# Rows of x0 stored by small transfers instead of transposes, in a recommendation tower on one core

**Profile.** How to read it: one execution, slowest core, us unless ns; L and a number is a source line. 1 busy time by engine, 2 the same in 40 slices (tenths; PEclk the granted TensorE clock), 3 DMA queues, 4 the chain that set the end, 5 groups by cost and what they waited for, 6 DMA issues and landing times.

```text
span 1333.1 us, 22862 instructions
## 1 busy us (share of the span) xinstructions
PE 1276.0 (96%) x6430; PEld 1041.9 (78%) x6430; DVE 1005.4 (75%) x2962; ACT 950.7 (71%) x3106; POOL 947.0 (71%) x988
## 2 busy tenths in 40 slices
PE   2599999999999999999999999999999999999997
PEld 1477888888888888788888888888888888888776
DVE  2089888668896688968897688966898688867870
ACT  3167888667885788857886688857888578866881
POOL 7778888767886678957897679866889245544462
PEclk9699999999999999999999999999999999999998
DMA  6145566634664446653666346644466526653441
GB/s 234 37 107 130 111 133 149 127 78 99 144 145 91 96 98 147 132 117 67 137 144 127 79 99 144 146 88 99 98 146 134 115 61 137 143 124 77 92 86 33
DMA packets 68395, 151.70 MB, mean 114 GB/s; under 512 B 18360, under 2 KB 23744, under 8 KB 68012
## 3 DMA queue, kind: packets, MB, share of 16 engines
q0 software_dynamic: 28416, 86.47, 35.1%
q1 hardware_dynamic: 39540, 63.29, 16.5%
q10 hardware_dynamic: 312, 0.48, 0.1%
HBM read 10.22 MB, written 0.00 MB: 8 GB/s over the span
## 4 chain that ended last, share of the span: by engine, by line
PE 90%; ACT 4%; POOL 3%; issue 1%; DVE 1%; DMA 1%; SPq 0%; DVEq 0%; POOLq 0%
PE part L744 22%; PE part L748 21%; PE part L745 20%; PE ps_top L767 5%; PE ps_x L727 4%; PE ps_x L724 4%; PE ps_x L725 4%; PE ps_misc L758 3%; POOL gathered L306 3%; ACT terms L484 2%; PE ps_top L779 2%; ACT pair_sums L466 1%; PE ps_top L788 1%; PE ps_misc L695 1%; PE ps_misc L712 1%
## 5 line engine op out<-in xcount | busy, mean ns | idle before, releaser
L484 ACT ACTIVATE terms<-part,x_t 128x128 f32<-128x128 f32 x2560 | 702.1, 407 | 276.4 <-PE part L748 275.1
L630 DVE SCALAR_TENSOR_TENSOR terms<-part,x_t,terms 128x128 f32<-128x128 f32 x2304 | 643.7, 343 | 151.6 <-PE part L748 141.3
L744 PE MATMUL part<-w_hi,x_hi 128*128 128x512 f32 (+1 forms) x1280 | 512.4, 400 | 0.9 <-ACT x_hi L459 0.5
L748 PE MATMUL part<-w_hi,x_lo 128*128 128x512 f32 (+1 forms) x1280 | 498.2, 389 | 0.0
L745 PE MATMUL part<-w_lo,x_hi 128*128 128x512 f32 (+1 forms) x1280 | 497.7, 389 | 0.0
L306 POOL DMA_INDIRECT gathered<-in_tbl,ids x312 | 347.1, 1112 | 72.1 <-issue 55.1
L744 PEld LDWEIGHTS part<-w_hi,x_hi 128*128 128x128 f32 x1280 | 241.1, 188 | 60.9 <-DVE terms L630 12.0
L748 PEld LDWEIGHTS part<-w_hi,x_lo 128*128 128x128 f32 x1280 | 240.6, 188 | 51.2 <-DVE x_lo L607 0.3
L745 PEld LDWEIGHTS part<-w_lo,x_hi 128*128 128x128 f32 x1280 | 241.6, 189 | 45.6
L327 POOL TENSOR_TENSOR terms<-terms 128x640 f32<-128x640 f32 x128 | 200.1, 1574 | 48.3 <-DVE prods L594 38.8
L594 DVE TENSOR_TENSOR prods<-x_shifted,x 117x512 f32<-117x512 f32 (+1 forms) x224 | 159.9, 714 | 10.7 <-DMA x_shifted<-x 10.3
(11 more groups left out here) (61 smaller groups left out, 915.1 us busy)
## 6 DMA issues: line engine op xcount, KB each, us to landing
terms<-terms POOLq DMA_DIRECT2D x128, 640.0 KB, 6.2
x_shifted<-x SPq DMA_DIRECT2D x634, 78.0 KB
gathered<-in_tbl,ids POOLq DMA_INDIRECT x312, 2.4
x<-x SPq DMA_DIRECT2D x62, 78.0 KB
pair_sums<-in_w SPq DMA_DIRECT2D x1, 2496.0 KB, 9.7
w<-in_w SPq DMA_DIRECT2D x1, 2496.0 KB
wt<-in_wt SPq DMA_DIRECT2D x1, 768.0 KB
wt<-in_wt SPq DMA_DIRECT2D x1, 512.0 KB
```

The costliest lines, as they stand in the source:

```text
L484: ins = act.activation(terms[p][q][:, unit(i), :], part[:, k * H:(k + 1) * H], ACT.Copy, scale=x0_t[n % 2][:, 2 * p + q, j:j + 1])
L630: dve.scalar_tensor_tensor(out=total, in0=parts[group_of(n, p, c, q) % PARTS][:, k * H:(k + 1) * H], scalar=x0_t[n % 2][:, 2 * p + q, j:j ...
L744: pe.matmul(out, hi, w1_hi[:, f, :], start=True, stop=False)
L748: pe.matmul(out, lo, w1_hi[:, f, :], start=False, stop=True).then_inc(s_part, 1)
```

**Starting point.**

- time, median of 3 runs: 1335.48 us (1335.01 to 1335.82)
- the profiled execution's own time: 1334.93 us
- its span in the trace: 1333.1 us
- TensorE matmul (PE) busy: 1276.0 us, 96%
- VectorE (DVE) busy: 1005.4 us, 75%
- ScalarE (ACT) busy: 950.7 us, 71%
- GpSimd (POOL) busy: 947.0 us, 71%
- packets of the DMA queue of SP (q1): 39540, 63.29 MB, 16.5% of 16 engines
- packets of the DMA queue of GpSimd (q0): 28416, 86.47 MB, 35.1% of 16 engines

**Computes.**

```python
def _cin_layer(X0, Xi, W, b):
    H = W.shape[0]                                   # 128
    F0_, Fi = (X0.shape[1], Xi.shape[1])             # 39, and 39 or 128
    Wr = W.reshape(H, F0_, Fi)
    return jnp.einsum('hjk,bjd,bkd->bhd', Wr, X0, Xi) + b[None, :, None]

e = jnp.stack([tbl_0[ids[:, 0]], ..., tbl_38[ids[:, 38]]], axis=1)    # 1024 x 39 x 16
X0 = e; Xi = X0; res = []
for W, b in Ws:                                      # three layers
    Xi = _cin_layer(X0, Xi, W, b)
    res.append(Xi.sum(axis=2))
z = jnp.concatenate(res, axis=1)                     # 1024 x 384
h = jnp.concatenate([z, dense_ctx], axis=1)
h = jnp.maximum(h @ W_top1 + b_top1, 0.0)
h = jnp.maximum(h @ W_top2 + b_top2, 0.0)
y = h @ W_top3
```

**Change tried.** For every group behind the first, x0 is no longer made by transposes. SP stores each field's gathered column, 128 samples of 16 floats, into that field's row of x0 by one transfer of 128 pieces of 64 bytes, 39 transfers a group, placed five at a time ahead of the shifted loads in the second block and four at the start of the third. TensorE's 16 transposes and ScalarE's four copies of these groups are dropped, with their waits. The copies of x0 and the gathers two groups ahead wait for the stores instead. The first group stays as it was.

```diff
-SPREAD_AT = ({}, {11: 0, 14: 1}, {4: 2, 11: 3}, {})
+ROWS_AT = {(1 + i // 7, i % 7): range(5 * i, min(5 * i + 5, NF)) for i in range(8)}
...
+        s_x0rows = [sem(f"x0_rows{i}_stored") for i in range(2)]
...
+        def x0_rows_count(g):
+
+            return 16 * NF * ((g + 1) // 2)
+
...
             def copy_x0(m):
                 g, blk = divmod(m, BLOCKS)
-                sp.wait_ge(s_x0, ROUNDS * (g + 1))
+                if g == 0:
+                    sp.wait_ge(s_x0, ROUNDS)
+                else:
+                    sp.wait_ge(s_x0rows[g % 2], x0_rows_count(g))
...
+            def store_rows(g, fields):
+                sp.wait_ge(s_gathered[g % 2], 16 * NF * ((g + 1) // 2))
+                if g >= 2:
+                    sp.wait_ge(s_prods, CHUNKS0 * BLOCKS * (g - 1))
+                    sp.wait_ge(s_turned, BLOCKS * (g - 1))
+                for f in fields:
+                    sp.dma_start(x0[g % 2][f:f + 1, :].rearrange("o (b d) -> o b d", d=D),
+                                 gathered[g % 2][:, f, :]).then_inc(s_x0rows[g % 2], 16)
...
                 for i in range(CHUNKS0):
                     k = CHUNKS0 * (n + 1) + SLOTS + i
+                    if (blk, i) in ROWS_AT and g + 1 < GROUPS:
+                        store_rows(g + 1, ROWS_AT[blk, i])
                     if k % (CHUNKS0 * BLOCKS) == 0 and k < CHUNKS0 * NB:
                         copy_x0(k // CHUNKS0)
...
-                if g >= 2:
-                    pool.wait_ge(s_spread, ROUNDS * (g - 1))
+                if g == 2:
+                    pool.wait_ge(s_spread, ROUNDS)
+                elif g > 2:
+                    pool.wait_ge(s_x0rows[g % 2], x0_rows_count(g - 2))
...
-                    if s - 1 in SPREAD_AT[blk] and g + 1 < GROUPS:
-                        store_x0(g + 1, SPREAD_AT[blk][s - 1])
...
-                        if turning and blk == 2:
-                            pe.wait_ge(s_x0, ROUNDS * (g + 1) + 3)
...
-                    if s in SPREAD_AT[blk] and turning:
-                        if s == 4:
-                            pe.wait_ge(s_x0t, n + 2)
-                        else:
-                            pe.wait_ge(s_p2out, 2 * pair_count(n - 1, 0))
-                        spread_x0(g + 1, SPREAD_AT[blk][s])
...
-                        if turning and blk == 1:
-                            pe.wait_ge(s_x0, ROUNDS * (g + 1) + 2)
```

More of the change, by code:

```diff
@@ L417, in _, with store_x0 @@
         def _(act):
[L418 to L426, removed]
+            def store_x0(i):
+                act.wait_ge(s_spread, i + 1)
+                act.activation(x0[0][0:NF, :].rearrange("p (b d) -> p b d", d=D)[:, BLOCK:GROUP, i * ROUND:(i + 1) * ROUND],
+                               parts[i + 1][0:NF, :].rearrange("p (d b) -> p b d", d=ROUND)[:, BLOCK:GROUP, :],
                                ACT.Copy).then_inc(s_x0, 1)
@@ L544, in _ @@
                 if c < ROUNDS:
-                    store_x0(0, c)
+                    store_x0(c)
             store_x1(0)
@@ L683, in _, with spread_x0 @@
         def _(pe):
[L684 to L687, removed]
-                else:
[L689 to L692, removed]
+            def spread_x0(i):
+                pe.wait_ge(s_first[0], 16 * EARLY)
+                pe.wait_ge(s_first[1], 16 * (NF - EARLY))
                 for k in range(ROUND):
                     d = i * ROUND + k
-                    ins = pe.transpose(dst[0:NF, k * GROUP:(k + 1) * GROUP], gathered[g % 2][:, :, d], ident[:])
+                    ins = pe.transpose(parts[i + 1][0:NF, k * GROUP:(k + 1) * GROUP], gathered[0][:, :, d], ident[:])
                 ins.then_inc(s_spread, 1)
@@ L819, in _ @@
                         pe.wait_ge(s_x0first, 2)
-                    spread_x0(0, c)
+                    spread_x0(c)
                 layer0(0, c)
@@ L835, in _ @@
                         layer0(n + 1, LAYER0_AT[s])
-                    turning = blk in (1, 2) and g + 1 < GROUPS
                     if s == 2 and more:
```

**Estimate beforehand.** TensorE was taken to bound the kernel; dropping 28 sets of transposes at 0.44 us saves 12.3 us, with nothing charged for the stores: 1335.5 - 12.3 = 1323 us, range 1319 to 1352.

**Effect.** New time over old: 0.9958, so close to no change.

The changed kernel took 1330.01 us (median of 6 runs, 1328.98 to 1330.31) against 1335.43 us before, on the same chip: a ratio of 0.9958, 95% interval 0.9948 to 0.9968. It is faster, by 5.4 us where 12.3 us had been forecast, and the time lies inside the stated range.

The account below looks back on a forecast made before the run.

Parts of the forecast that it names:

- TensorE bounds the kernel and the transposes are worth 0.44 us a set: TensorE busy 1276.0 of 1333.1 us; four transposes take 0.44 us of chain a set, 28 sets giving 12.3 us.
- the last delayed load lands some 10 us ahead of its product and no stall follows: Second block of a group: SP's 45 us of transfers overload it only locally, with five chunks loaded ahead; no time charged.
- The forecast's mean of 38.5 us a block: Estimated block length, the span less its first and last stretch over 32 blocks, set against SP's 45 us of transfers.
- the rival: Stores hold SP's queue or DMA engines, busy with folds too, 1.3 us each; products stall, 1379 us; chance of slower 0.28.
- a store costs 0.79 us to issue: On SP's queue, each added store issues in about 0.79 us; 35 in a group's second block take 27 us.
- The strongest way to the other side: 128 pieces of 64 bytes hold SP's queue 1.3 us; loads 18 us later, 8 us stall a group, 1379 us; slower 0.28.

**Why the prediction was right in direction and wrong in size.**

**The main cause.** The change gains what the dropped transposes took, about 1.75 us a group or 12.3 us in seven, and loses 7.3 us in one place: in the first group SP falls behind with its transfers while GpSimd's folds hold the DMA engines, the shifted loads for the products come late, and TensorE stalls. The third block of that group takes 41.7 us where the same program takes 34.4 us once the stall is gone; 12.3 - 7.3 = 5.0 us, and 5.4 us was measured. With the transposes put back in that group alone the kernel gained 10.7 us, so the other six groups gain in full.

**That TensorE bounds the kernel and the transposes are worth 0.44 us a set: right.** Four transposes were forecast at 0.44 us on the chain, 28 sets at 12.3 us. The 26 blocks behind the first group's third, in which x0 is made for six groups, went from 1000.7 to 989.8 us, 10.9 us against 6 x 4 x 0.44 = 10.6 us. With the stall removed, by leaving out half the first group's stores or most of the folds' work in the first three blocks, the kernels took 13.2 and 13.9 us less than before, about the full forecast within their intervals.

**That the last delayed load lands some 10 us ahead of its product and no stall follows: wrong, and this is the step that failed.** It was reckoned for groups whose second block carries the former group's last layers. There it held: that block takes 49.5 us, and from 185 us on no product waited for a load, though SP waits for the gather in every group (49.1 us in seven waits, 7.7 at most). The second group's second block, between two starts:

```profile
L475 ACT ACTIVATE x_hi<-ps_x,bias x2: 740/744/747, 253.2 to 302.7; 128x512 fp32r<-128x512 f32 x2
```

The first group has no former group, its second block takes 34.4 us (108.3 to 142.7 us), and the stall of 7.3 us that follows was not in the sum. The forecast's mean of 38.5 us a block hid both lengths. I had said that only the groups behind the first have the longer block, and then did not charge the first one. The short block was not enough by itself: with small folds all 66 issues of SP fitted and nothing stalled. The forecast had put the folds' effect on SP's issues and loads at nothing in its sum, and left it to the rival.

**That a store costs 0.79 us to issue: too high for the quiet case, and wrong in kind.** The median was 0.60 us, less than a shifted load's 0.744 us. But while a fold's packets were moved an issue took 1.3 to 2.9 us, and no single price describes that. In the changed kernel 202 of the 216 issues of stores and shifted loads above 1 us overlap packets of the folds, and only 135 of the 691 shorter ones do (a count from the trace's packets; packets of folds are in flight for 552 of 1327.6 us). The queues from 117 to 124 us, while the two folds issued at 115.69 us are moved (packets, MB, share of the 16 engines):

```profile
q0 software_dynamic: 315, 1.32, 95.2%
q1 hardware_dynamic: 527, 0.03, 6.5%
```

The fold's queue has the 16 DMA engines for nearly all of the stretch, and SP's queue moves 0.03 MB in 7 us. Cutting the first blocks' folds to a tenth, with all 39 stores kept, shortened SP's run of issues from 57.1 to 47.4 us and removed the whole stall. The Trainium skill's "DMA: Bandwidth & Descriptors", in the section "SWDGE vs HWDGE vs iDMA", says that each DMA engine takes turns between the queues that feed it. This trace agrees as far as that both queues move packets during these folds, 315 and 527, but the engines' time is split very unevenly between them.

**Two parts make the backlog, and either one's removal ends it.** Storing 20 of the 39 rows in the first group (the others left at zero), with the folds at full size, gave a third block of 34.4 us; so did small folds with all 39 stores. Thus neither the number of stores nor the folds alone make the stall; the two together overfill the short block. A third part, the 5.1 us that SP stands waiting for the gather at the head of the stores, is smaller: without it the stores began 4.3 us sooner, but the third block only fell from 41.7 to 39.9 us, since the stores then met a fold earlier.

**The strongest way to the other side, that small pieces hold SP's queue for 1.3 us each: half right.** Issues of 1.3 us and more did come, but nearly all during folds, and the 64-byte pieces were not what held the engines. The packets of SP's queue rose from 39540 to 78852 and its share from 16.5% to 18.6%: 0.186 x 16 x 1327.6 less 0.165 x 16 x 1333.1 is about 432 us of engine time, 11 ns for each of 39312 packets and 2% of the 16 engines' time. By the byte the pieces were dear: the 2.26 MB added to that queue took 432 us, 5.2 bytes a ns, where its 63.29 MB before took 3519 us, 18 bytes a ns. The Trainium skill's "DMA: Bandwidth & Descriptors", under "Why small descriptors are slow (HBM only)", says that transfers from SBUF to SBUF do not suffer the penalty of small descriptors. The pieces here go from SBUF to SBUF and took 3.4 times as long a byte, so the measurement goes against that sentence. All the pieces were still there when small folds ended the stall, so their price was too small in sum to make it.

**What to carry to other kernels.**

Before you move work to a queue that runs in order, reckon the shortest block that the queue must fit into, the first and last rounds of the loop by themselves, and not the mean block. Price an issue both alone and while the largest other transfers are moved, since here the same store took 0.6 us or up to 2.9 us. When transfers that feed a tight chain stand behind others in one queue, count the issues ahead of them and not only their bytes. Here the 39 stores of a group cost SP 23 us at the quiet 0.60 us each, and their packets some 4 us of all 16 engines (an estimate: 39 x 144 packets of 11 ns, over 16).

**What the runs showed of the hardware.**

A transfer of 128 pieces of 64 bytes was issued faster (0.60 us) than one of 39 rows of 2 KB (0.744 us), though it has more pieces.

A stall cost more than its waits. TensorE's waits for VectorE's terms in the first group of the changed kernel add up to 4.9 us, 4.5 of them in the third block, but that block grew by 7.3 us against 34.4. Part of the rest is TensorE's clock. These are stretches of the changed kernel just after a wait of 1.8 us that ended at 160.2 us (busy time of each engine, then the granted clock, DMA share and GB/s):

```profile
160.00:165.00 5.00, 4.84 (x18) 3.44 (x19) 2.85 (x9) 1.65 (x5) 2.59 (x3) 0.66 0.29 58
165.00:170.00 5.00, 4.49 (x21) 3.51 (x19) 2.81 (x9) 2.79 (x10) 1.99 (x3) 1.00 0.27 56
...
160.90:164.30 3.40, 3.40 (x13) 2.21 (x13) 1.25 (x5) 0.58 (x2) 1.29 (x2) 0.50 0.31 59
```

The clock was granted at half, 1.2 instead of 2.4 GHz, for 3.4 us (160.9 to 164.3 us) and was back in full behind it; 3.4 us at half speed is 1.7 us of work lost. Some 1 us of the 7.3 stays unexplained. The clock also fell for 3.4 us (166.3 to 169.7 us) in the run whose first group did not wait for the gather, which stalled as well, and it did not fall in this stretch in the runs without the stall.
